# A fused cross-attention kernel whose head-pair loop is made one pair deeper

### What is the reference?

```python
def _cross_attention(q_in, kv_in, wq, bq, wk, bk, wv, bv, wo, bo, bias_k, bias_v):
    qh = (q_in @ wq + bq).reshape(b, q_len, H, K)          # H = 16, K = 128
    kh = concat([(kv_in @ wk + bk).reshape(b, t, H, K), bias_k])
    vh = concat([(kv_in @ wv + bv).reshape(b, t, H, K), bias_v])
    logits = einsum('bqhk,bthk->bhqt', qh, kh) / sqrt(K)
    weights = softmax(logits)
    ctx = einsum('bhqt,bthk->bqhk', weights, vh).reshape(b, q_len, H * K)
    return ctx @ wo + bo

x = gated_attention(x, ctx)                                # 16 heads of 16
x = x + _cross_attention(layer_norm(x), ctx, ...1)
x = x + _cross_attention(layer_norm(x), ctx, ...2)
x = x + gelu(layer_norm(x) @ w_fc1 + b_fc1) @ w_fc2 + b_fc2
```

### Which lines change?

In a layer's loop, a step now has the scores of pair p, the query projection of p+2, the transposes of p-1, the values product of p-2, the output projection of p-3, and then the fill. The other engines' programs follow: ScalarE makes the exponentials before it copies the last transposes and cuts the values of p-2; VectorE takes the fill of the step before right after the maxima, and the low part of the values of p-2 after the normalisation. The loop now holds all pairs, with a drain of two values products and three output projections behind each layer; two fills of the drain change places, and the PSUM ring has the query projection ahead of the step's fill.

```diff
@@ END_FILL @@
-    {"transposes": [(K, 10)], "values": [(V, 5, 1)], "output": [(V, 6, 0), (K, 11)], "norm": [(K, 12)],
+    {"values": [(K, 10)], "transposes": [(V, 5, 1)], "output": [(V, 6, 0), (K, 11)], "norm": [(K, 12)],
@@ projection_order @@
         for p in range(first, first + LP):
-            order += STEP_FILL[p]
             if p + 2 < first + LP:
                 order.append((Q, p + 2))
+            order += STEP_FILL[p]
@@ TensorE, the loop of a layer @@
                 project_q(first)
                 fill(END_FILL[l]["queries"])
                 project_q(first + 1)
-                for p in range(first, min(last + 3, PAIRS - 2)):
-                    if p <= last:
-                        scores(p)
-                    if first < p <= last + 1:
-                        transposes(G0 + p - 1)
-                    if p <= last + 1:
-                        fill(STEP_FILL[p] if p <= last else END_FILL[l + 1]["transposes"])
+                for p in range(first, last + 1):
+                    scores(p)
                     if p + 2 <= last:
                         project_q(p + 2)
-                    if p == last + 1:
-                        values(p - 1)
-                    if first + 2 <= p:
-                        output(p - 2)
-                    if first < p <= last:
-                        values(p - 1)
-                    if p == last + 1:
-                        fill(END_FILL[l + 1]["values"])
+                    if p - 1 >= first:
+                        transposes(G0 + p - 1)
+                    if p - 2 >= first:
+                        values(p - 2)
+                    if p - 3 >= first:
+                        output(p - 3)
+                    fill(STEP_FILL[p])
+                if l < LAYERS - 1:
+                    fill(END_FILL[l + 1]["values"])
+                    values(last - 1)
+                    transposes(G0 + last)
+                    output(last - 2)
+                    fill(END_FILL[l + 1]["transposes"])
+                    values(last)
+                    output(last - 1)
+                    output(last)
 
             p = PAIRS - 1
-            scores(p - 1)
-            transposes(G0 + p - 2)
-            fill(STEP_FILL[p - 1])
-            values(p - 2)
-            scores(p)
-            transposes(G0 + p - 1)
-            fill(STEP_FILL[p])
-            output(p - 3)
             pe.wait_ge(xb_add, LAYERS)
             pe.matmul(o_ps[:, 0:HID], ident[:, :], xb[:, :], start=False, stop=False)
+            values(p - 1)
             transposes(G0 + p)
-            values(p - 1)
             output(p - 2)
             values(p)
             output(p - 1)
@@ ScalarE @@
                 query_hi(first)
                 fill_hi(END_FILL[l]["queries"])
                 query_hi(first + 1)
-                for p in range(first, min(last + 2, PAIRS - 2)):
-                    if p > first:
-                        copy_transposed(G0 + p - 1)
-                    if p <= last:
-                        exponentials(G0 + p, sc, 1.0, TOK)
-                    fill_hi(STEP_FILL[p] if p <= last else END_FILL[l + 1]["transposes"])
+                for p in range(first, last + 1):
+                    exponentials(G0 + p, sc, 1.0, TOK)
                     if p + 2 <= last:
                         query_hi(p + 2)
-                    if first < p:
-                        values_hi(p - 1)
-                    if p <= last:
-                        splits_hi(p)
-                    if p == last + 1:
-                        fill_hi(END_FILL[l + 1]["values"])
+                    if p - 1 >= first:
+                        copy_transposed(G0 + p - 1)
+                    if p - 2 >= first:
+                        values_hi(p - 2)
+                    fill_hi(STEP_FILL[p])
+                    splits_hi(p)
+                if l < LAYERS - 1:
+                    fill_hi(END_FILL[l + 1]["values"])
+                    values_hi(last - 1)
+                    copy_transposed(G0 + last)
+                    fill_hi(END_FILL[l + 1]["transposes"])
+                    values_hi(last)
 
             p = PAIRS - 1
-            copy_transposed(G0 + p - 2)
-            exponentials(G0 + p - 1, sc, 1.0, TOK)
-            values_hi(p - 2)
-            copy_transposed(G0 + p - 1)
-            exponentials(G0 + p, sc, 1.0, TOK)
+            values_hi(p - 1)
             copy_transposed(G0 + p)
-            values_hi(p - 1)
             values_hi(p)
 
 
@@ VectorE @@
                 fill_lo(END_FILL[l]["output"] + END_FILL[l]["norm"])
                 query_lo(first)
                 fill_lo(END_FILL[l]["queries"])
-                for p in range(first, min(last + 2, PAIRS - 2)):
-                    if first + 2 <= p < last:
-                        values_lo(p - 2)
-                    if p <= last:
-                        maxima(p)
+                for p in range(first, last + 1):
+                    maxima(p)
+                    if p - 1 >= first:
+                        fill_lo(STEP_FILL[p - 1])
                     if p < last:
                         query_lo(p + 1)
-                    if last <= p <= last + 1:
+                    if p < PAIRS - 1:
+                        split_wo_hi(p // 2, p % 2)
+                    normalise(G0 + p)
+                    if p - 2 >= first:
                         values_lo(p - 2)
-                    if p <= last:
-                        split_wo_hi(p // 2, p % 2)
-                        normalise(G0 + p)
-                    fill_lo(STEP_FILL[p] if p <= last else END_FILL[l + 1]["transposes"])
                     if W2_AT <= p < W2_AT + W2_PARTS:
                         i = p - W2_AT
                         dve.wait_ge(d_w2, 16)
                         dve.tensor_copy(w2_part(w2H, i), w2_part(w2_s, i)).then_inc(w2_hi, 1)
-                    if p == last + 1:
-                        values_lo(p - 1)
-                        fill_lo(END_FILL[l + 1]["values"])
-
-            p = PAIRS - 1
-            maxima(p - 1)
-            values_lo(p - 3)
-            query_lo(p)
-            split_wo_hi((p - 1) // 2, (p - 1) % 2)
-            normalise(G0 + p - 1)
-            maxima(p)
-            fill_lo(STEP_FILL[p - 1])
-            values_lo(p - 2)
-            normalise(G0 + p)
-            fill_lo(STEP_FILL[p])
-            values_lo(p - 1)
+                fill_lo(STEP_FILL[last])
+                if l < LAYERS - 1:
+                    fill_lo(END_FILL[l + 1]["values"])
+                    values_lo(last - 1)
+                    fill_lo(END_FILL[l + 1]["transposes"])
+                    values_lo(last)
+
+            values_lo(PAIRS - 2)
 
             dve.wait_ge(o_mm, LAYERS * LP)
             norm(NORMS - 1, [o_ps[:, 0:HID]], [xn[:, :]], TT + LAYERS)
```

More of the change, by code:

```diff
@@ L85 @@
 END_FILL = [
-    {"transposes": [], "values": [(V, 2, 1)], "output": [(V, 3, 0), (V, 3, 1)], "norm": [(K, 4)], "queries": [(K, 5)]},
-    {"transposes": [(K, 10)], "values": [(V, 5, 1)], "output": [(V, 6, 0), (K, 11)], "norm": [(K, 12)],
+    {"values": [(V, 2, 1)], "transposes": [], "output": [(V, 3, 0), (V, 3, 1)], "norm": [(K, 4)], "queries": [(K, 5)]},
+    {"values": [(K, 10)], "transposes": [(V, 5, 1)], "output": [(V, 6, 0), (K, 11)], "norm": [(K, 12)],
      "queries": [(K, 13)]},
@@ L120, in projection_order @@
         first, end = l * LP, END_FILL[l]
-        order += end["transposes"] + end["values"] + end["output"] + end["norm"]
+        order += end["values"] + end["transposes"] + end["output"] + end["norm"]
         order += [(Q, first)] + end["queries"] + [(Q, first + 1)]
         for p in range(first, first + LP):
-            order += STEP_FILL[p]
             if p + 2 < first + LP:
                 order.append((Q, p + 2))
+            order += STEP_FILL[p]
     order += [(A, PAIRS - 1)] + [("F", i) for i in range(FT // 2)]
@@ L546, in _ @@
             fill(END_FILL[0]["values"])
+            fill(END_FILL[0]["transposes"])
             gated_output(NG0 - 1)
@@ L977, in _ @@
                 fill_lo(GATED_FILL.get(k, []))
-            fill_lo(END_FILL[0]["values"])
+            fill_lo(END_FILL[0]["values"] + END_FILL[0]["transposes"])
             dve.wait_ge(d_x, 16)
```

### What did one profiled run look like?

One profiled execution on the slowest core, in us unless ns is written; L12 is line 12 of the kernel. 1 busy time (PEld: TensorE's weight loads), 2 busy tenths in 40 slices (PEclk: granted clock), 3 DMA queues, 4 the chain that ended last, 5 costly groups with the idle time before them and its releaser, 6 DMA issues.

```text
span 167.8 us, 3261 instructions; the slowest of 8 cores (157.7 to 167.8 us)
## 1 busy us (share of the span) xinstructions
PE 145.8 (87%) x1088; PEld 131.6 (78%) x1088; DVE 117.6 (70%) x280; ACT 101.3 (60%) x275; POOL 82.2 (49%) x85
## 2 busy tenths in 40 slices
PE   7699049999899997998999919999789789999993
PEld 7576037877668997998999819899789789879993
DVE  2366074787866479999999462656989999981561
ACT  3631343898578577869667704585688466636550
POOL 2133085568856029786699960000777966600000
PEclk9879956999999999999999987999999999999999
DMA  4797999368999153667826971003832201200000
GB/s 90 214 317 168 383 229 273 103 203 295 287 218 313 55 205 111 197 237 209 290 74 141 306 313 61 0 4 118 319 145 109 64 0 63 66 2 0 4 0 31
DMA packets 9233, 26.08 MB, mean 155 GB/s; under 512 B 1152, under 2 KB 2048, under 8 KB 8960
## 3 DMA queue, kind: packets, MB, share of 16 engines
q1 hardware_dynamic: 9216, 25.87, 50.1%
HBM read 25.74 MB, written 0.13 MB: 154 GB/s over the span
## 4 chain that ended last, share of the span: by engine, by line
PE 35%; DVE 26%; DMA 13%; issue 10%; ACT 8%; SPq 3%; POOL 3%; ACTq 0%; DVEq 0%; POOLq 0%
DVE pr L860 10%; DMA wk_raw<-wk 8%; ACT pr L711 6%; PE ring L265 5%; DMA wo_raw<-wo 5%; PE ring L266 5%; PE ring L267 5%; DVE nb L853 4%; PE pt_ps L487 4%; PE ring L426 3%; DVE woH L900 2%; PE ring L660 2%; DVE aL L893 2%; PE a_ps L578 2%; PE sc L440 2%
## 5 line engine op out<-in xcount | busy, mean ns | idle before, releaser
L860 DVE TENSOR_SCALAR pr<-pr,rs 128x256 f32<-128x256 f32 x48 | 34.3, 754 | 0.8
L1091 POOL TENSOR_TENSOR woL<-wo_raw,woH 128x512 fp32r<-128x512 f32 x15 | 19.4, 1295 | 31.4 <-DVE woH L900 31.4
L487 PE MATMUL pt_ps<-ident,pr 128*128 128x128 f32 x96 | 16.3, 295 | 16.2 <-DVE pr L860 16.2
L487 PEld LDWEIGHTS pt_ps<-ident,pr 128*128 128x128 f32 x96 | 10.9, 147 | 20.5 <-DVE pr L860 19.9
L1083 POOL TENSOR_TENSOR wvL<-wv_raw,wvH 128x512 fp32r<-128x512 f32 x15 | 19.2, 1291 | 11.3 <-ACT wvH L702 11.3
L1083 POOL TENSOR_TENSOR wkL<-wk_raw,wkH 128x512 fp32r<-128x512 f32 x16 | 20.8, 1319 | 3.5 <-ACT wkH L702 3.5
L719 ACT ACTIVATE pt<-pt_ps 128x512 f32<-128x512 f32 x24 | 14.2, 592 | 13.3 <-PE pt_ps L487 13.2
L265 PE MATMUL ring<-ctxH,wkH 128*128 128x256 f32 x64 | 19.8, 309 | 0.0
L267 PE MATMUL ring<-ctxH,wkL 128*128 128x256 f32 x64 | 18.4, 288 | 0.0
L266 PE MATMUL ring<-ctxL,wkH 128*128 128x256 f32 x64 | 18.4, 288 | 0.0
L711 ACT ACTIVATE pr<-sc,nb 128x257 f32<-128x257 f32 x32 | 14.9, 475 | 4.6 <-DVE nb L853 4.4
(11 more groups left out here) (122 smaller groups left out, 384.3 us busy)
## 6 DMA issues: line engine op xcount, KB each, us to landing
wv_raw<-wv SPq DMA_DIRECT2D x8, 512.0 KB, 6.4
wk_raw<-wk SPq DMA_DIRECT2D x8, 512.0 KB, 7.6
bv_b<-bv_rows SPq DMA_DIRECT2D x8, 512.0 KB, 6.4
wq_raw<-wq SPq DMA_DIRECT2D x8, 512.0 KB, 5.6
wo_raw<-wo SPq DMA_DIRECT2D x16, 256.0 KB, 3.2
w_s<-w SPq DMA_DIRECT2D x2, 1024.0 KB, 8.2
w0o_s<-w0o SPq DMA_DIRECT2D x1, 512.0 KB, 16.9
rows_b<-out_rows SPq DMA_DIRECT2D x1, 384.0 KB, 18.4
```

What stands on the lines that cost most here:

```text
L487: mm = pe.transpose(pt_ps[:, c:c + P], pr[:, s % 2, h, tt * P:(tt + 1) * P], ident[:, :])
L860: t = dve.tensor_scalar(pr[:, s % 2, h, 0:SEQ], pr[:, s % 2, h, 0:SEQ], rs[:, s % 2, h:h + 1], None, ALU.mult)
L1091: pool.tensor_tensor(half(flat(woL[:, n % 2]), h), half(wo_raw[:, :], h), as_f32(half(flat(woH[:, n % 2]), h)), ALU.subtract).then_inc(wo_ ...
```

### How fast was the old version?

| | us |
|---|---|
| time, median of 3 runs (166.27 to 166.6) | 166.51 |
| span of the profiled execution, slowest of 8 cores | 167.8 |
| spans of the other cores | 157.7 to 165.0 |
| TensorE busy | 145.8 |
| VectorE busy | 117.6 |
| ScalarE busy | 101.3 |
| GpSimd busy | 82.2 |

### Faster or slower?

The kernel now needs 0.73% more time.

The changed kernel takes 167.89 us against 166.62 us (medians of 20 runs each): a ratio of 1.0073, with a 95% interval of 1.0041 to 1.0105. It is slower by about 1.3 us.

The account below looks back on a forecast made before the run. It took VectorE and TensorE together as the limit, with only TensorE's gaps to win. From 166.5 us, plus 1.4 (first layer), minus 1.2 (second layer's loop), plus 0.1 (second layer's end) gave 166.8 us, range 164.9 to 168.4.

Parts of the forecast that it names:

- the first two terms: First layer 1.4 us longer behind its wait for output weights; second layer's loop 1.2 us shorter.
- the third: End of the second layer: moves by about 0.1 us, added to the time.
- The limit: Second layer: VectorE and TensorE both nearly full, no work removed, so only TensorE's gaps, 3.6 us, can be won.
- So I give the second layer's loop about a third of its gaps back.: Second layer's loop: VectorE work per step unchanged and nearly full, so the loop gets only 1.2 us shorter.
- no longer wait for a fresh copy: Loop: values and output products would be freed from waiting for a just-made copy; no separate size given.
- The open wait before the last output: End of first layer: one output product cannot hide the copy and subtraction, leaving 0.76 us open.
- product counts behind the late transfer: First layer, behind VectorE's wait for output weights: the numbers of products differ by some 0.1 us.
- The late transfer: First layer's last step: VectorE waits 3.57 us for output weights, earlier gains are lost there; work behind grows 1.4 us.
- the strongest way to the other side: Output-weight transfer starts and lands earlier, second layer gives back most of 3.6 us: about 164.5 us; no separate chance.

### Why was the prediction right in its range and wrong in its steps?

It forecast 166.8 us, slightly slower, and 167.89 us came out (kernel before: 166.62). The sum was plus 1.4 us for the first layer on a slow core, minus 1.2 us for the second, plus 0.1 us for the end. On the slow core that it reasoned about (core 1 of both profiles) the first layer got 1.2 us shorter, from 55.2 to 54.0 us, and all behind it 2.4 us longer, from 60.6 to 63.0 us. So the first two terms had the wrong sign and the third was too small by 1.2 us, and the errors nearly cancelled: that the total came close is luck. The chances, 0.42 for slower against 0.40 for faster, left the sign open as well.

- **The limit.** It said that VectorE and TensorE bound the loop together and that no work is removed, so that only TensorE's gaps can be won. The latter held, and it is the first half of the main cause. In the second layer's loop VectorE was busy 33.3 of 38.5 us before and 34.9 of 39.6 us after, and TensorE waited for nothing but VectorE's normalised tile before.
- **"So I give the second layer's loop about a third of its gaps back."** This step failed. The part from the second update of x to the last scores got longer by 1.1 us (38.5 to 39.6), not shorter by 1.2 us. It assumed constant VectorE work. But in the new order more of the normalisation falls on GpSimd's subtractions: 14 normalisations went from a mean of 837 to 965 ns, 1.8 us together. It also took TensorE's waits for waits that a later place would shorten. They fell from 6.7 to 3.7 us over both layers, but 3.9 us of new ones came: the scores wait for the exponentials (1.1 us), a key projection waits until VectorE has read the query projection three places ahead of it in the ring (1.1 us), the last output waits (0.7 us), and so do values products (1.0 us).
- **The products "no longer wait for a fresh copy."** There was no such wait to win: on none of the eight cores did a values or an output product wait in the kernel before.
- **The drain.** The open wait before the last output was forecast as 0.76 us and measured 0.65 us, right. Left out was that one pair's values and output products, 0.8 us each, leave the first layer's loop for its drain, and one values product that of the second. The remark that the product counts behind the late transfer differ by some 0.1 us is about a core that waits there; on a core that does not, the drain pays for them unless the loop gets shorter by as much. Measured on a core whose transfers come in time, the drain of the first layer grew from 11.9 to 14.0 us, and the end of the program from the last scores on from 22.1 to 23.4 us, where 0.1 us was forecast.
- **The late transfer.** It said that what the earlier steps win is waited away at a transfer of output weights at the end of the first layer, and that the work behind it gets 1.4 us longer. The second part was right in size: on the slow core the stretch from the cast of these weights to the second update of x went from 9.5 to 10.8 us (from 9.7 to 11.3 us where the transfer was left out of both kernels). The first part failed: counted from the first update of x, this cast came 2.5 us sooner (43.2 us instead of 45.7 us), since the transfer was issued 1.3 us sooner and landed 7.1 us after its issue instead of 8.3 us. This is the first half of what the prediction gave as the strongest way to the other side. Its second half, that the second layer gives back most of its waits, did not come.

The main cause of the outcome: the deeper order had no wait to remove. In the kernel before TensorE never waited for a copy, a low part or an output, only for VectorE's normalised tile. The change took 1.6 us of TensorE work out of the first layer's loop and 0.8 us out of the second's. The loops got no shorter (together 1.4 us longer), and the drains, where TensorE is busy 12.5 of 14.0 us in the first layer, got 3.4 us longer: the 2.4 us of moved work and 1.0 us more. On a core that no transfer delays this is 4.8 us from the first update of x on, and 4.4 us in its span (157.7 to 162.1 us). When GpSimd's subtractions were cut from 512 to 32 columns in both kernels, which leaves TensorE the limit in the loops, the loops gave back 1.0 us, the drains still grew by 3.9 us, and the difference fell from 4.8 to 2.9 us. Neither half of the change helps alone: with the new inner order at the old depth the time was 171.3 us, with the depth and the old inner order 172.5 us.

Why only 1.3 us of this shows in the time is measured too. The kernel before waits up to 3.6 us on its slow cores for one transfer of output weights that lands late, and its first layer takes up to 3.5 us longer there; in the profile of the changed kernel the layer differs by at most 0.5 us between the cores. With that transfer left out of both, the kernel before takes 162.8 us and the changed one 166.95 us, a difference of 4.15 us (5.6 us between their fastest executions).

What stays open: how the 1.4 us of the longer loops divide between the longer normalisations and the new waits was not measured apart, nor what the drains lose beyond the moved work. Why the transfer lands late on some cores and not on others was not tried, and neither was why the cores reach the first update of x at different times (45.3 to 52.0 us in the profile of the kernel before, 45.0 to 46.9 us in that of the changed one).

### What carries over to other kernels?

Before making a pipeline deeper, list what the engine whose products are delayed really waits for. If it waits only for the engine that sets the pace of the loop, greater depth hides nothing, and the work that leaves the loop is paid in every drain. What the new order did buy here is slack against a late transfer: the same wait of 1.8 us made the layer 2.9 us longer before and 0.5 us longer after. Compare the best cores of the two programs with one another, and not only the slowest: a wait that only slow cores have hid about 3 of 4.4 us of loss here. A new order of the same instructions may still change how long they take, as the normalisations beside GpSimd's subtractions did.

### What did the hardware show that was not expected?

- The same normalisation of 128x256 took 0.34 us at its shortest, mostly in a gap between two of GpSimd's two-input subtractions, and 1.3 us (2.67 us for two) beside them, as long as the subtractions themselves (1.28 and 1.31 us). With those cut to 32 columns the kernel before went from 166.0 to 153.2 us, the largest effect of any run here.
- A 64 KB transfer behind two of 512 KB landed 7.9 us after its issue, as late as a 256 KB one in its place (8.3 us). The Trainium skill ("DMA: Bandwidth & Descriptors", Queues, rings and completion order) says that on each DMA engine the descriptors of a ring are consumed in order; the trace agrees, since cutting the size of the last in line to a quarter brought its landing only 0.4 us forward.
- After a long wait the granted clock fell, and this is a part of what the late transfer costs: on core 1 of the kernel before, where TensorE had waited 3.8 us until 99.95 us, it was 1.00 of full speed (2.4 GHz) from 92 to 98 us and 0.50 (1.2 GHz) from 100 to 102 us. The 12 matmuls of a key projection there started within 2.4 us, and within 1.3 us at full clock in the changed kernel.
